# One spreading matmul per pair of heads, and the feed-forward inner sum on VectorE instead of TensorE

## What was changed

- The second 16 rows of each block of 32 partitions now carry the low part of the reciprocals: one VectorE instruction makes `rden_parts` = `rden` + `lo_rows` x `rden_hi`, where `lo_rows` is -1 in the second 16 rows of each 32 and 0 elsewhere. `pair_sel` has a 1 for both rows, and `a_spread` is one matmul for each pair of heads instead of two. VectorE waits once for the constants ahead of the first one.
- `b_g2` moves from TensorE and ScalarE to VectorE: one multiply with bias and seven dependent multiply-adds on 128 x 512 f32 in SBUF. The PSUM use `g2`, the block weights `w2blk` and ScalarE's move of `g2` are gone.
- All eight `q` tiles are moved from PSUM by ScalarE (four of them were VectorE's). `b_down2` moves from between `a_q` 6 and 7 to between `a_k` 2 and 3.
- GpSimd makes `lo_rows` by two selects more, and `pair_sel` by eight selects instead of four.

```diff
-        STEP_B_BANKS = [("g2", 7), ("down2", 6), ("k1", 5), (("v1", 0), 7), (("v1", 1), 6), (("v1", 2), 5), (("v1", 3), 7),
+        STEP_B_BANKS = [("down2", 6), ("k1", 5), (("v1", 0), 7), (("v1", 1), 6), (("v1", 2), 5), (("v1", 3), 7),
                         (("xT", 1), 6), ("q1", 5)]
...
-            yield from [("a_q", 5), ("a_q", 6), ("b_down2",), ("a_q", 7)]
-            for i in range(4):
-                yield ("a_k", i)
+            yield from [("a_q", 5), ("a_q", 6), ("a_q", 7)]
+            yield from [("a_k", 0), ("a_k", 1), ("a_k", 2), ("b_down2",), ("a_k", 3)]
...
-        Q_ON_DVE = (4, 5, 6, 7)
+        Q_ON_DVE = ()
         K_ON_DVE = (0, 1, 2)
...
+                for k in range(4):
+
+                    select(lo_rows[:], [[0, 1]], 32 * k - 1, -1, ALU.is_ge, 0.0)
+                    select(lo_rows[:], [[0, 1]], 32 * k + 15, -1, ALU.is_ge, -1.0)
                 for q in range(4):
-
-                    select(pair_sel32[:, 2 * q:2 * q + 2, :].rearrange("p a (s n) -> p a s n", s=2),
-                           [[-64, 2], [-32, 2], [0, 64]], -q, 1, ALU.not_equal, 1.0)
-                step(pool.tensor_tensor(same_unit[:], ident[:, 0:M], ident[:, M:], ALU.add))
+                    for part_at in (0, 16):
+                        select(pair_sel32[:, 2 * q:2 * q + 2, :].rearrange("p a (s n) -> p a s n", s=2),
+                               [[-64, 2], [-32, 2], [0, 64]], -q - part_at, 1, ALU.not_equal, 1.0)
...
-                for i in range(UNITS):
-                    last = dve.tensor_scalar(w2blk[:, i, :], same_unit[:], fcol[:, 2, i:i + 1], None, ALU.mult)
-                last.then_inc(s_late_done, 1)
...
             def a_rden(t, b):
                 cols_b = slice(b * N, (b + 1) * N)
+                if isinstance(t, int) and t == 0 and b == 0:
+                    dve.wait_ge(s_consts, 1)
...
-                split(rden_lo[:, cols_b], rden[:, cols_b], rden_hi[:, cols_b]).then_inc(sems["rden_split"], 1)
+                dve.scalar_tensor_tensor(out=rden_parts[:, cols_b], in0=rden_hi[:, cols_b].bitcast(F32), scalar=lo_rows[:, 0:1],
+                                         in1=rden[:, cols_b], op0=ALU.mult, op1=ALU.add).then_inc(sems["rden_split"], 1)
...
+            def b_g2(t, part):
+
+
+                for i in range(2 * part, 2 * part + 2):
+                    if i < UNITS - 1:
+                        wait(dve, "hid_ready", t, i + 1)
+                    else:
+                        wait_moved(dve, "s2", t)
+                    if i == 0:
+                        ins = dve.tensor_scalar(g2[:], hid2[i], fcol[:, 2, i:i + 1], b2col[:, 0:1], ALU.mult, ALU.add)
+                    else:
+                        wait(dve, "g2_step", t, i)
+                        ins = dve.scalar_tensor_tensor(out=g2[:], in0=hid2[i], scalar=fcol[:, 2, i:i + 1], in1=g2[:],
+                                                       op0=ALU.mult, op1=ALU.add)
+                    ins.then_inc(sems["g2_step"], 1)
...
-            def b_g2(t, part):
-                if part == UNITS // 2 - 1:
-                    wait_full(act, "g2", t)
-                    act.activation(g2[:], bank("g2"), ACT.Identity, bias=b2col[:, 0:1]).then_inc(moved_of("g2"), 1)
...
-                pe.matmul(bank(("spread", i)), pair_sel[:, i, :], rden_hi[:], start=True, stop=False)
-                pe.matmul(bank(("spread", i)), pair_sel[:, i, :], rden_lo[:], start=False, stop=True).then_inc(full_of(("spread", i)), 1)
+                pe.matmul(bank(("spread", i)), pair_sel[:, i, :], rden_parts[:], start=True, stop=True).then_inc(full_of(("spread", i)), 1)
...
-            def b_g2(t, part):
-                if part == 0:
-                    wait_free(pe, "g2", t)
-                if part < UNITS // 2 - 1:
-                    wait(pe, "hid_ready", t, 2 * part + 2)
-                else:
-                    wait_moved(pe, "s2", t)
-                for i in range(2 * part, 2 * part + 2):
-                    r = slice(M * (i % 2), M * (i % 2) + M)
-                    last = pe.matmul(bank("g2")[r, :], w2blk[:, i, :], hid2[i], start=(i < 2), stop=(i >= UNITS - 2))
-                if part == UNITS // 2 - 1:
-                    last.then_inc(full_of("g2"), 1)
...
             def b_down2(t):
-                wait_moved(pe, "g2", t)
+                wait(pe, "g2_step", t, UNITS)
```

More of the change, by code:

```diff
@@ L92, in gated_layers @@
         up2_c = sb("up2_c", [P, UNITS])
-        same_unit = sb("same_unit", [P, M])
-        w2blk = sb("w2blk", [P, UNITS, M])
         b2col = sb("b2col", [P, 1])
@@ L121, in gated_layers @@
         rden = a_f32[:, 0, :]
-        rden_hi, rden_lo = sb("rden_hi", [P, TOK], F32R), sb("rden_lo", [P, TOK], F32R)
+        rden_hi, rden_parts = sb("rden_hi", [P, TOK], F32R), sb("rden_parts", [P, TOK], F32R)
+        lo_rows = sb("lo_rows", [P, 1])
         xs = sb("xs", [P, 4, GB, D])
@@ L334, in gated_layers @@
                         ("xt_f32_ready", 1), ("xt_hi_ready", 3), ("c3_hi_ready", 1), ("c3_split", 1), ("c3_gathered", 1),
-                        ("hid_ready", UNITS - 1), ("kmask_ready", 2), ("s1_done", GB), ("max_ready", GB), ("shifted", GB), ("p1_ready", GB),
+                        ("hid_ready", UNITS - 1), ("g2_step", UNITS), ("kmask_ready", 2), ("s1_done", GB), ("max_ready", GB), ("shifted", GB), ("p1_ready", GB),
                         ("sums_ready", GB), ("rsum_ready", 1),
@@ L540, in a_setup @@
                 pool.memset(pair_sel32[:], 0.0)
+                pool.memset(lo_rows[:], 0.0)
                 pool.memset(b2col[:], 0.0)
@@ L950, in _ @@
             run(dve, {"a_weights": a_weights, "a_late": a_late, "a_late_up2": a_late_up2, "n_norm_stats": n_norm_stats, "n_norm": n_norm, "n_split": n_split, "a_q": a_q, "a_k": a_k, "a_scores": a_scores,
-                      "a_rden": a_rden, "a_spread": a_spread, "a_x1": a_x1, "a_ln2": a_ln2, "a_turn2": a_turn2, "b_down2":
+                      "a_rden": a_rden, "a_spread": a_spread, "a_x1": a_x1, "a_ln2": a_ln2, "a_turn2": a_turn2, "b_g2": b_g2, "b_down2":
                       b_down2, "a_c3": a_c3, "b_ln3_stats": b_ln3_stats, "b_ln3": b_ln3, "b_turn3": b_turn3, "b_v1": b_v1, "b_shift": b_shift, "b_scores": b_scores, "b_probs":
@@ L1111, in _ @@
             run(act, {"a_setup": a_setup, "a_late": a_late, "n_turn": n_turn, "a_q": a_q, "a_k": a_k, "a_v": a_v, "a_scores":
-                      a_scores, "a_av": a_av, "a_ln2": a_ln2, "a_turn2": a_turn2, "a_up2": a_up2, "b_g2": b_g2, "a_c3": a_c3, "b_k1": b_k1, "b_kmask": b_kmask,
+                      a_scores, "a_av": a_av, "a_ln2": a_ln2, "a_turn2": a_turn2, "a_up2": a_up2, "a_c3": a_c3, "b_k1": b_k1, "b_kmask": b_kmask,
                       "b_turn3": b_turn3, "b_q1": b_q1, "b_exp": b_exp, "b_probs": b_probs, "b_mix": b_mix, "b_merge_turn": b_merge_turn,
@@ L1275, in a_s2 @@
                 if isinstance(t, int) and t == 0:
-                    pe.wait_ge(s_late_done, 3)
+                    pe.wait_ge(s_late_done, 2)
                 wait_moved(pe, ("xT", 0), t)
@@ L1440, in _ @@
             run(pe, {"a_late": a_late, "n_turn": n_turn, "a_q": a_q, "a_k": a_k, "a_v": a_v, "a_scores": a_scores, "a_den":
-                     a_den, "a_av": a_av, "a_spread": a_spread, "a_wo": a_wo, "a_turn2": a_turn2, "a_s2": a_s2, "b_g2": b_g2,
+                     a_den, "a_av": a_av, "a_spread": a_spread, "a_wo": a_wo, "a_turn2": a_turn2, "a_s2": a_s2,
                      "b_down2": b_down2, "a_c3": a_c3, "b_k1": b_k1, "b_turn3": b_turn3, "b_q1": b_q1, "b_v1": b_v1, "b_scores":
```

## What the kernel has to compute

```python
H, D, M, INNER = 16, 64, 64, 16
# first cross-attention: 16 heads of 64
attn = softmax(clip(q @ k.T * D ** -0.5, -11, 11))
out = einsum('bhns,bhsd->bhnd', attn, v)          # then out @ Wo + bo
x = x + tanh(g_xattn[0]) * (out_rows @ Wo + bo)

# first feed-forward: 64 channels with 16 inner units each
s = layernorm(x) @ Win + bin_                     # (b, t, 64)
h = relu(s[..., None] * W1 + b1)                  # (b, t, 64, 16)
g = einsum('btmh,mh->btm', h, W2) + b2            # sum over the inner units
x = x + tanh(g_ffn[0]) * (g @ Wout + bout)

# then the second cross-attention (16 heads of 8, strided keys)
# and the second feed-forward (16 experts, top 2, and a shared one)
```

## Where the time went without the edit

| | |
|---|---|
| median of 3 runs | 474.09 us (469.72 to 476.21) |
| profiled execution | 471.31 us, its span 469.6 us, mean granted TensorE clock 0.964 |
| busy, TensorE matmul | 408.3 us (87% of the span) |
| busy, VectorE | 294.0 us (63%) |
| busy, ScalarE | 218.3 us (46%) |
| busy, GpSimd | 82.1 us (17%) |
| chain that ended last | TensorE 67%, VectorE 18%, ScalarE 6%, issue 3% |

### Its profile

How to read it: one execution, slowest core, us unless ns; L and a number is a source line. 1 busy time by engine, 2 the same in 40 slices (tenths; PEclk the granted TensorE clock), 3 DMA queues, 4 the chain that set the end, 5 groups by cost and what they waited for, 6 DMA issues and landing times.

```text
span 469.6 us, 8965 instructions
## 1 busy us (share of the span) xinstructions
PE 408.3 (87%) x3555; PEld 316.1 (67%) x3555; DVE 294.0 (63%) x915; ACT 218.3 (46%) x372; POOL 82.1 (17%) x151
## 2 busy tenths in 40 slices
PE   0689997998999999998999999989999997567497
PEld 0568786575778877576768876667779684445375
DVE  3647854375898666457888664557887664690443
ACT  2537615645555176154553367246552543243140
POOL 3861003240100123040100123030001041200100
PEclk9999997999999999999999999999999999895599
DMA  6720000200000000200000001000000000000000
GB/s 180 208 67 8 1 1 3 63 0 2 3 1 1 2 0 22 66 1 3 1 1 1 2 0 45 0 1 2 1 3 0 2 1 22 0 1 1 0 1 22
DMA packets 16704, 8.75 MB, mean 19 GB/s; under 512 B 4744, under 2 KB 16408, under 8 KB 16536
## 3 DMA queue, kind: packets, MB, share of 16 engines
q1 hardware_dynamic: 16664, 8.19, 6.3%
HBM read 7.14 MB, written 1.05 MB: 17 GB/s over the span
## 4 chain that ended last, share of the span: by engine, by line
PE 67%; DVE 18%; ACT 6%; issue 3%; SPq 2%; DMA 1%; POOL 1%; DVEq 0%
PE ps L1434 8%; PE ps L1120 8%; PE ps L1121 6%; PE ps L1124 6%; PE ps L1127 6%; PE ps L1259 4%; PE ps L1360 4%; PE ps L1238 4%; PE ps L1292 3%; PE ps L1227 3%; DVE p L856 3%; PE ps L1343 3%; DVE mx L842 3%; PE ps L1211 2%; PE ps L1426 2%
## 5 line engine op out<-in xcount | busy, mean ns | idle before, releaser
L603 POOL TENSOR_TENSOR b_rs<-b_mv,eps 128x4 f32<-128x4 f32 x12 | 2.4, 203 | 252.6 <-DVE b_mv L778 252.6
L1434 PE MATMUL ps<-down_w,hid 128*128 128x128 f32 x320 | 42.4, 281 | 0.3 <-ACT hid L1101 0.3
L1434 PEld LDWEIGHTS ps<-down_w,hid 128*128 128x128 f32 x320 | 38.1, 191 | 5.5 <-issue 4.1
L1024 ACT COPY qT<-ps 128x512 f32<-128x512 f32 x32 | 18.8, 587 | 45.7 <-PE ps L1238 45.7
L842 DVE TENSOR_REDUCE mx<-ps 128x4 f32<-128x480 f32 (+1 forms) x64 | 20.6, 385 | 23.7 <-PE ps L1343 23.6
L743 DVE TENSOR_SCALAR probs<-probs 120x512 f32<-120x512 f32 x64 | 25.8, 423 | 14.8 <-ACT probs L1018 12.4
L943 DVE TENSOR_TENSOR hid<-ps,hid 128x512 f32<-128x512 f32 x32 | 21.6, 685 | 19.8 <-PE ps L1426 19.8
L1018 ACT ACTIVATE probs<-ps 120x512 f32<-120x512 f32 x64 | 32.8, 597 | 1.9 <-PE ps L1211 1.9
L1238 PEld LDWEIGHTS ps<-probs,v 120*64 120x64 f32 x512 | 27.9, 137 | 6.7 <-issue 6.7
L1259 PE MATMUL ps<-wo_s,qT 128*128 128x128 f32 x256 | 32.3, 275 | 0.0
L1259 PEld LDWEIGHTS ps<-wo_s,qT 128*128 128x128 f32 x256 | 31.4, 191 | 1.2
(11 more groups left out here) (234 smaller groups left out, 955.2 us busy)
## 6 DMA issues: line engine op xcount, KB each, us to landing
c_in<-in_ctx_dram SPq DMA_DIRECT2D x8, 240.0 KB, 3.3
x_in<-in_x_dram SPq DMA_DIRECT2D x4, 256.0 KB, 3.0
kT<-in_L_xattn_Wkv_dram SPq DMA_DIRECT2D x1, 1024.0 KB, 8.5
hid<-in_L_ffn_w_dram SPq DMA_DIRECT2D x2, 512.0 KB, 5.4
out_dram<-xs SPq DMA_DIRECT2D x4, 256.0 KB, 2.3
kT<-in_L_xattn_Wq_dram SPq DMA_DIRECT2D x1, 512.0 KB, 6.4
wo_s<-in_L_xattn_Wo_dram SPq DMA_DIRECT2D x1, 512.0 KB, 7.4
hid<-in_L_ffn_sfc_dram SPq DMA_DIRECT2D x3, 128.0 KB, 4.3
```

Source lines behind the costliest of these rows:

```text
L1434: last = pe.matmul(bank("down4")[:, b * D:(b + 1) * D], hid[:, i, b * N:(b + 1) * N], down_w[:, i, :], start=(i == EB and b == 0), stop=(i ...
```

## A guess before measuring

The prediction took TensorE to bound the kernel where the change acts: 474.1 - 13.5 (inner sum, three groups) - 6 (spreading) + 3.5 (tail) = 458 us, with 450 to 466 us in 8 of 10 cases.

## Measured

Change in run time: -2.5%.

The changed kernel took 461.65 us (median of 6 runs, 458.75 to 469.28) against 473.41 us of before (6 runs, 469.72 to 476.21). The ratio is 0.9752, 95% interval 0.9706 to 0.9798: 11.7 us less. In a later series the same kernel took 458.94 us (4 runs) against 470.51 us (7 runs), ratio 0.9716 (0.9637 to 0.9796). Medians here are over all runs; the ratios leave out runs in which the clock was disturbed, so the two can differ by a few tenths of a per cent. The profiled execution took 459.32 us, its span is 457.4 us.

What follows compares the result with a forecast made beforehand.

Steps and rivals of the forecast that it cites:

- Direction and mechanism: Middle groups: TensorE's matmuls run back to back, so work leaving it shortens the time; faster by over 2% with 0.84.
- VectorE has room for the sum: Middle group: VectorE's eight steps take about 6 us, from near 187 to near 193, about when the first k tile is ready.
- VectorE's k moves held TensorE: Middle group, kernel before: VectorE's k moves hold TensorE until 200.15 us; with 2 us of q moves gone they come earlier.
- The first woven group: First of three groups where the inner sum leaves TensorE: 4.5 us saved, as in each of the others.
- Spreading: Eight spreading matmuls fewer per group: 1.4 us saved in three groups and 1.8 us in the first, 6 us.
- The tail: Nothing hides VectorE's sum: down product 2.4 us later, lower clock after TensorE idles about 1 us more; 3.5 us lost.

## Review

### Why the prediction was right, and which terms of its sum were mis-sized

**Direction and mechanism: right.** The forecast was 458 us, within 450 to 466; measured were 461.65 us against 473.41 (ratio 0.9752, 0.9706 to 0.9798), 11.7 us less where 16 were forecast. The main cause is that work left TensorE where TensorE set the pace. In the second and third woven group (the groups whose first half runs together with the second half of the group before) the stretch from the first q matmul to the first scores fell from 24.77 and 24.81 us to 20.33 and 20.30, which is 4.4 and 4.5 us each, by the sum that went to VectorE; the forecast said 4.5. With only the new order of q moves and down product, and the sum left on TensorE, those two stretches took 24.80 us each and the kernel was 0.4% slower (ratio 1.0044, 1.0007 to 1.0081), so the order alone is not the cause: the sum that leaves TensorE is. With the sum on VectorE and the new order, but two spreading matmuls for each pair, the kernel took 4.9 us less than before (ratio 0.9896, 0.9857 to 0.9935), and with the single spreading matmul as the only change 3.8 us less (0.9919, 0.9866 to 0.9971). Whether the sum would gain as much in the old order was not run.

**VectorE has room for the sum: right.** The eight steps were put at about 6 us; they take 6.5 us in the second woven group (182.68 to 189.21): one of 0.54 us and seven of 0.75, which start 0.86 us apart, each waiting for the one before. The k moves follow them directly and end at 190.90, and the down product runs at 189.38 between two k tiles. ScalarE's eight q moves (5.47 us) keep pace with TensorE.

**VectorE's k moves held TensorE: wrong, though no term hung on it.** The forecast also read from the kernel before that these moves held TensorE until 200.15 us, and that it helps when they come earlier. TensorE had its own k tiles until 200.1 us. With the new order alone, in which VectorE has no q moves and stands idle for 10.33 us ahead of its k moves, the stretch took 24.80 us as against 24.77.

**The first woven group: mis-sized.** 4.5 us were forecast as in the others, and 0.6 came (25.58 to 24.96 us); in the four other traces with VectorE's sum it was 2.2. The step that failed is that one middle group was read and taken for all three. In the first there is no second half of an earlier group, so no down products of the experts lie between the s2 product (the normalised x times `Win`) and q; ScalarE makes eight `hid2` tiles first, and TensorE waits 1.78 us for its first q move (1.1 to 2.3 us in the other four traces), which the summing matmuls had covered before. Another 1.5 us is the difference between traces of the same code with and without a second stretch at the lower clock there: 24.96 us in one trace of the whole change and 23.43 us in the other, with a mean granted clock of 0.86 and 0.94 up to the second attention's first scores. The two levels are 2.4 GHz (1.00) and 1.2 GHz (0.5).

**Spreading: mis-sized.** 6 us were forecast for the eight matmuls a group that are gone, 4.6 came, and 4.35 in the trace where this part was changed alone. In the three later groups it is 1.0 us each instead of 1.4, and in the first 1.2 to 1.5 instead of 1.8. Timeline of the changed kernel:

```profile
242.26 1.17 PE L1262 MATMUL ps<-rden_parts,pair_sel 128*128 128x512 f32 x4
242.61 0.69 DVE L893 TENSOR_TENSOR hid<-ps,rsum 128x512 f32<-128x512 f32 x1 [0.53 <-PE ps L1141]
243.22 3.07 DVE L761 TENSOR_TENSOR qT<-ps,qT 128x512 f32<-128x512 f32 x5
243.36 0.66 PE L1141 MATMUL ps<-ident,hid 128*128 128x128 f32 x4
...
243.96 1.16 PE L1272 MATMUL ps<-wo_s,qT 128*128 128x128 f32 x8
```

The four spreading matmuls now end before VectorE has normalised the second attention's mix and multiplied the first pair, and the output product (L1272) needs the first pair's multiply. The page has that as a new wait of its weight loads for VectorE, 1.1 us in all, where the kernel before had none for VectorE (columns: busy time and mean ns, then idle time before):

```profile
L1272 PEld LDWEIGHTS ps<-wo_s,qT 128*128 128x128 f32 x256 | 31.4, 192 | 1.7 <-DVE qT L761 1.1
```

A part of the freed time became a wait for VectorE. The forecast had counted TensorE's rows and not the two VectorE operations that stand behind the mix.

**The tail: both terms about right, and the total under them by luck.** 3.5 us were forecast, 2.4 by the later down product and 1 by the clock. From the last output residual to the down product the tail lost 2.9 us (4.33 to 7.25), and from there to the second attention's first scores 1.1 us (11.10 to 12.21), at a clock of 0.72 instead of 0.85. Together that is 4.0 us (15.43 to 19.46). Then it won 2.5 us back in the stretch behind, to the o1 product (the second attention's output product), whose instructions did not change (26.96 to 24.50 us), at a clock of 0.93 instead of 0.82, and 0.2 us in the rest; the net is 1.4 us. No term of the forecast stood for that. With the sum put back on TensorE in the tail alone, the first stretch was 3.1 us shorter than in the whole change on the same chip and the next 4.0 us longer at a clock of 0.71 instead of 0.93, and the kernel took 458.74 us against 458.94. In these traces the length of the tail follows where the lower clock falls in it as much as the work. With TensorE kept busy by matmuls of no use during VectorE's sum, the clock in the first stretch was 0.91 instead of 0.73 and the stretch was only 0.4 us shorter, so the clock's price in that stretch is small; the kernel took 461.76 us, 2.8 more than the whole change, for a reason that is open. What decides where the lower clock falls behind it is open: of the traces with VectorE's sum in the tail three had 0.93 in the stretch to the o1 product and one had 0.73; the four with TensorE's sum had 0.82, 0.90, 0.68 and 0.71.

**The clock outside the tail: not in the sum.** The attention of the last group took 39.35 instead of 37.83 us at a granted clock of 0.96 instead of 1.00; nothing in it had changed but 0.06 us a batch in VectorE's low part. It may be a price of the change: all four traces of kernels with both parts have this stretch in the last group's attention (39.35 to 39.42 us at 0.96), and the four others have none there (37.80 to 37.84 us at 1.00). No run shows why. Of these four the kernel before has no such stretch in the other groups' attention either, and the three with a part of the change have one or two (41.66 to 41.84 us at 0.96 against 40.10 to 40.22 at 1.00). In the second woven group one trace of the whole change has such a stretch and the other has none (41.80 and 40.20 us). The Trainium skill, page "TensorE: Matmul & The Clock Gate", section "What's actually happening", says that the array runs at full or at half clock and that the number of slow matmuls of one kernel varies from run to run. The traces agree: matmuls of 128 x 512 behind one another take 0.40 or 0.63 us, and two executions of the whole change differ in where the lower clock lies.

Summed over the profiled pair: the two later groups -9.0, spreading -4.6, first woven group -0.6, a start that varies by itself -1.3, a clock stretch +1.5, the tail +1.4, the rest +0.4: -12.2 us. The start and the clock stretch, which were in no term of the forecast, nearly cancel by chance; without them the terms that were forecast gave 12.8 us of the 16.

### What to carry to other kernels

Work that leaves a saturated engine is worth its issue time, and the receiving engine costs nothing as long as its queue ends before the next consumer: here 4.8 us of matmuls became 6.5 us of VectorE and the stage still lost 4.5 us. Read each instance of a stage by itself, for the first has no neighbour to cover the new waits and the last has nothing to hide the slower engine. Where the clock level moves, a stretch whose work is unchanged can move by 4 us, so compare such stretches by length and granted clock, and whole runs at like granted clock, before a difference of a few us is believed.

### What the runs showed of the hardware

- One multiply-add in the first woven group took 1.83 us where the other 27 took 0.75, in the same place in both traces of the whole change (1.83 and 1.84 us), and in the three other traces with VectorE's sum (1.84 to 1.85 us). GpSimd's addition of two SBUF tensors begins within 0.01 us of it each time:

```profile
81.54 1.28 POOL L602 TENSOR_TENSOR xb<-x_in,bo_b 128x512 f32<-128x512 f32 x1
```

```profile
81.53 5.26 DVE L812 SCALAR_TENSOR_TENSOR g<-hid,fcol,g 128x512 f32<-128x512 f32 x5
```

  Both read two SBUF tensors. GpSimd's addition takes 1.28 to 1.29 us here and 1.27 to 1.28 us in the kernels where VectorE has no sum beside it, so VectorE's instruction is the one that is longer. That the one holds the other is argued from their times and was not tried; it costs nothing here, since VectorE then waits 2.48 us for the first k tile.
- A single half-clock stretch in an attention stage cost 1.5 to 1.6 us of 38 to 40 us, though TensorE is idle for 2.6 to 4.3 us of such a stage even at the full clock.
